# The last two attention units' outputs written by GpSimd into the output projection's input buffer, and 26 instead of 30 products kept behind attention

## The edit

GpSimd writes the results of units 62 and 63 (DIRECT and the one after it) into blocks 6 and 7 of the projection's input buffer of chunk 7, in place of OTT; they have no store and no load. The store that the chunk's load needs is that of unit 61, and the load brings six blocks in place of eight. The first product of tile 28 waits for GpSimd's counter at its blocks 6 and 7. Attention is paced over four more heavy entries: left is 26 in place of 30.

```diff
--- before.py
+++ after.py
@@ -284,6 +284,12 @@
 
 
 HEAVY = ("q", "k", "v", "f", "p")
+DIRECT = NUNIT - 2
+
+
+def loaded_by(i):
+
+    return min(HPN * i + HPN, DIRECT) - 1
 
 
 def step_cols(k):
@@ -326,7 +332,7 @@
     heavy = [e[0] in HEAVY for e in other]
     first = other.index(("v", 3, 1))
     end = len(other) - 1
-    left = 30
+    left = 26
     while left:
         left -= heavy[end]
         end -= 1
@@ -366,7 +372,7 @@
 
     for n, e in enumerate(other):
         if e[0] == "ol":
-            while HPN * e[1] + HPN - 1 not in stored:
+            while loaded_by(e[1]) not in stored:
                 if ends:
                     spread()
                 elif stores:
@@ -817,8 +823,11 @@
                     e.wait_ge(v_oe, u + 1)
                     if u >= 2:
                         e.wait_ge(d_os[u % 2], 16 * (u // 2))
-                    e.tensor_tensor(OTT[:, u % 2, :], OS[:, u % 2, :], RR[:, u % 2, :],
-                                    ALU.mult).then_inc(g_ot, 1)
+                    if u == DIRECT:
+
+                        filled(e, ("p", 4 * (NCHUNK - 3) + 3, 1))
+                    to = OTT[:, u % 2, :] if u < DIRECT else otc(NCHUNK - 1)[:, u % HPN, :]
+                    e.tensor_tensor(to, OS[:, u % 2, :], RR[:, u % 2, :], ALU.mult).then_inc(g_ot, 1)
 
         G_CONST = 16
 
@@ -892,21 +901,22 @@
                     e.wait_ge(v_a[l], n + 1)
                     e.dma_start_transpose(out=x, in_=XN[:, XNUSE[("a", l, n)] % NXN, :]).then_inc(
                         d_t[TDMA[en][0]], 16)
-                elif en[0] == "os":
+                elif en[0] == "os" and en[1] < DIRECT:
                     u = en[1]
                     e.wait_ge(g_ot, u + 1)
                     e.dma_start(out=od[u // HPN, u % HPN], in_=OTT[:, u % 2, :]).then_inc(d_os[u % 2], 16)
                 elif en[0] == "ol":
                     i = en[1]
-                    u = i * HPN + HPN - 1
+                    u = loaded_by(i)
                     e.wait_ge(d_os[u % 2], 16 * (u // 2 + 1))
                     e.wait_ge(d_os[(u - 1) % 2], 16 * ((u - 1) // 2 + 1))
                     if i >= 2:
                         filled(e, ("p", 4 * (i - 2) + 3, 1))
                     else:
                         filled(e, ("v", NTILE - 1, 1) if i else ("f", 0, NTILE - 1, 1))
-                    e.dma_start(out=otc(i),
-                                in_=od[i].rearrange("h p f -> p h f")).then_inc(d_ol[i % 2], 16)
+                    hps = u - i * HPN + 1
+                    e.dma_start(out=otc(i)[:, 0:hps, :],
+                                in_=od[i, 0:hps].rearrange("h p f -> p h f")).then_inc(d_ol[i % 2], 16)
                 elif en[0] == "xl":
                     m = en[1]
                     b, use = x_home(m)
@@ -1031,6 +1041,8 @@
                         a = XT2[:, i % 2, dc, t * 128:(t + 1) * 128]
                         b = WQKV[:, 2, dc, h * 512:(h + 1) * 512]
                     elif kind == "p":
+                        if n == NTILE - 4 and h == 0 and dc >= DIRECT % HPN:
+                            e.wait_ge(g_ot, NUNIT + dc - HPN + 1)
                         a = otc(i)[:, dc, t * 128:(t + 1) * 128]
                         b = WP[:, dc, h * 512:(h + 1) * 512]
                     else:
```

## The program it belongs to

```python
x = x + 0.5 * ffn(layernorm(x))        # top-2 gate of 7, shared + expert product
x = x + attention(layernorm(x))
x = x + 0.5 * ffn(layernorm(x))

def attention(x):                      # 16 heads of 64, causal
    q = (x @ Wq.T + bq); k = (x @ Wk.T + bk); v = (x @ Wv.T + bv)   # split in heads
    att = softmax(where(causal, q @ k.T * scale, -inf))
    y = (att @ v).reshape(B, T, C)
    return y @ Wp.T + bp               # the output projection

def ffn(x):
    scores = softmax(x @ W_gate); w2 = top_k(scores, 2); w2 = w2 / w2.sum()
    return x @ W_shared.T + sum_of(w2) * (x @ W_expert.T) + bias
```

## Where the time went without the edit

| | before |
|---|---|
| median of 3 runs (lowest to highest) | 1275.39 us (1274.25 to 1278.98) |
| profiled execution: its own time | 1271.4 us |
| its span on the slowest core | 1269.8 us |
| TensorE busy / instructions | 1160.9 us (91%) / 9038 |
| VectorE, ScalarE, GpSimd busy | 755.5, 743.1, 444.6 us |
| granted TensorE clock, mean of cores | 0.979 to 0.984 |
| transfers od<-OTT | x64, 128.0 KB each, 3.1 us to landing |

### Profiler output for the unedited kernel

How to read it: one execution, slowest core, us unless ns; L and a number is a source line. 1 busy time by engine, 2 the same in 40 slices (tenths; PEclk the granted TensorE clock), 3 DMA queues, 4 the chain that set the end, 5 groups by cost and what they waited for, 6 DMA issues and landing times.

```text
span 1269.8 us, 28550 instructions; the slowest of 8 cores (1261.6 to 1269.8 us)
## 1 busy us (share of the span) xinstructions
PE 1160.9 (91%) x9038; PEld 434.3 (34%) x9038; DVE 755.5 (59%) x1366; ACT 743.1 (59%) x936; POOL 444.6 (35%) x310
## 2 busy tenths in 40 slices
PE   4779887997998999999899999999999999998987
PEld 2334332332332333333333333333333333333333
DVE  6674787777556455544645654556767564655555
ACT  3362133465666576777667556767666778776501
POOL 4422533245134204503421425434515061423242
PEclk9789899999999999999999999999999999999989
DMA  9979656597358437537443646756555664735152
GB/s 288 324 229 279 158 134 150 156 238 179 97 128 205 109 126 207 140 123 147 133 132 122 157 110 185 184 142 141 174 165 133 203 179 154 212 120 194 26 166 83
DMA packets 207302, 207.44 MB, mean 163 GB/s; under 512 B 127283, under 2 KB 172339, under 8 KB 207158
## 3 DMA queue, kind: packets, MB, share of 16 engines
q1 hardware_dynamic: 200256, 202.42, 58.6%
q10 hardware_dynamic: 6902, 3.20, 1.0%
HBM read 117.49 MB, written 67.11 MB: 145 GB/s over the span
## 4 chain that ended last, share of the span: by engine, by line
PE 69%; DVE 12%; issue 8%; DMA 4%; ACT 3%; SPq 3%; POOL 1%; DVEq 0%; ACTq 0%; POOLq 0%
PE PS L1039 42%; PE PS L983 10%; PE PS L960 10%; PE PS L991 4%; DVE PT L1226 2%; DVE BNS L1119 2%; DMA XC<-x 1%; PE PS L1103 1%; ACT PT L1338 1%; SPq L893 1%; DVE XN L1148 1%; DVE VST L1201 1%; DVE ATT L1226 1%; DVE QKS L1190 1%; DVE XC L1175 1%
## 5 line engine op out<-in xcount | busy, mean ns | idle before, releaser
L1338 ACT ACTIVATE PT<-PS,MB 128x1024 bf16<-128x1024 f32 (+3 forms) x428 | 401.4, 989 | 150.4 <-PE PS L960 150.2
L1039 PE MATMUL PS<-XT,WQKV 128*128 128x512 bf16 x1024 | 246.5, 386 | 8.4 <-DVE QKS L1190 3.5
L1039 PE MATMUL PS<-WF,XT 128*128 128x512 bf16 x1024 | 247.7, 387 | 3.4 <-DVE VST L1201 2.8
L813 POOL TENSOR_TENSOR SQ<-QKS 128x512 bf16<-128x512 bf16 x128 | 147.3, 1155 | 285.7 <-DVE QKS L1190 256.1
L1338 ACT ACTIVATE ATT<-PS,MB 128x1024 bf16<-128x1024 f32 x212 | 193.8, 965 | 63.3 <-PE PS L960 62.4
L820 POOL TENSOR_TENSOR OTT<-OS,RR 128x512 bf16<-128x512 f32 x64 | 82.2, 1284 | 378.9 <-ACT RR L1349 378.7
L960 PE MATMUL PS<-ATT 64*128 64x512 bf16 (+3 forms) x1280 | 180.3, 350 | 4.5 <-ACT PT L1338 3.5
L795 POOL TENSOR_TENSOR XC<-XC,BF 128x1024 f32<-128x1024 f32 x48 | 106.3, 2217 | 103.8 <-DVE XN L1148 103.8
L1039 PEld LDWEIGHTS PS<-XT,WQKV 128*128 128x128 bf16 x1024 | 92.1, 99 | 146.3 <-issue 53.9
L1039 PEld LDWEIGHTS PS<-WF,XT 128*128 128x128 bf16 x1024 | 92.7, 99 | 141.5 <-issue 49.9
L983 PE MATMUL PS<-PT,ATT 128*32 128x512 bf16 (+3 forms) x1712 | 119.6, 356 | 16.4 <-DVE PT L1226 16.3
(11 more groups left out here) (104 smaller groups left out, 1050.9 us busy)
## 6 DMA issues: line engine op xcount, KB each, us to landing
XC<-x SPq DMA_DIRECT2D x30, 512.0 KB, 7.3
x1d<-XC SPq DMA_DIRECT2D x30, 512.0 KB, 4.7
XC<-x1d SPq DMA_DIRECT2D x18, 512.0 KB, 8.2
out<-XC SPq DMA_DIRECT2D x18, 512.0 KB, 3.3
ATT<-qd SPq DMA_DIRECT2D x64, 128.0 KB, 3.6
od<-OTT SPq DMA_DIRECT2D x64, 128.0 KB, 3.1
ATT<-kd SPq DMA_DIRECT2D x16, 512.0 KB, 5.7
ATT<-vd SPq DMA_DIRECT2D x16, 512.0 KB, 6.5
```

What stands on the lines that cost most here:

```text
L813: e.tensor_tensor(SQ[:, m % 8, :], q, q, ALU.mult).then_inc(g_sq, 1)
L1039: m = e.matmul(sbank(en), a, b, start=(dc == 0), stop=(dc == DCN - 1))
L1338: e.activation(ptile(k)[:, 2 * m:2 * m + 2, off:512], PS[:, S_BANK + 2 * m:S_BANK + 2 * m + 2, off:512], AF.Exp, bias=MB[:, u // HPN, hp % ...
```

## On the chip

New time over old: 0.9945, so faster.

| | before | after |
|---|---|---|
| median (lowest to highest) | 1277.16 us (1273.0 to 1409.97, 8 runs) | 1267.93 us (1265.58 to 1274.56, 8 runs) |
| profiled execution: its own time | 1271.4 us | 1270.53 us |
| its span on the slowest core | 1269.8 us (core 3) | 1269.0 us (core 7) |
| TensorE busy | 1160.9 us | 1156.3 us |
| transfers od<-OTT | x64 | x62 |

The ratio is 0.9945, 95% interval 0.9918 to 0.9972: 7.0 us less at 1275.6 us (the median of all 26 executions of the kernel before), with an interval of 3.6 to 10.5 us less. A few executions had one die disturbed and far longer (the 1409.97 us is one); ratios leave them out.

A forecast was written before the change was run, and what follows sets the result against it. TensorE was taken to bound the kernel where the change acts. Removing 3.85 us of gap and 2.92 us of low clock, 6.8 us in all, gave 1275.4 - 6.8 = 1268.6 us, taken as 1268.8, range 1265 to 1274.

The forecast's parts named there:

- the gap hangs on a serial chain and nothing replaces it: Ahead of tile 28: GpSimd's last-unit work, its store (2.25 us) and eight-block load (7.99 us) hold TensorE up 3.85 us.
- the load of six blocks: Chunk 7's load, depending on unit 61: issued about 1210 us, 7.99 us long, landing near 1218, ahead of 1221.2.
- GpSimd's last product: End of attention: 1.23 us product behind two additions ended at 1218.60, ready near 1219.9, before block 7's read about 1222.7.
- gap and clock: Around tile 28: 3.85 us of TensorE idle and 2.92 us of low clock over 32 products go, 6.8 us in all.
- the pacing: Over attention: four more entries move its end back by up to 7.0 us of TensorE's time, at a 0.2 us cost.
- the turns in two PSUM banks: In attention: four more entries must share two PSUM banks, so 1268.8 us is taken in place of 1268.6.

## Review

### Why the prediction was right, and where its sum was not

**The outcome and its main cause.** The kernel became 7.0 us faster (ratio 0.9945, 0.9918 to 0.9972); 1268.8 us was forecast, 1267.93 measured. The main cause is that the output of attention's last unit no longer goes to memory and back before tile 28's projection. Before, TensorE stood still there for 3.17 us on the mean of eight cores and ran at a low clock after it, so that tile 28 to the end took 43.66 us; afterwards the idle time is nothing and the end takes 41.89 us. With the direct write alone the kernel was 4.6 us faster. With the whole change, but the load made to wait so that 3.88 us of idle time came back, it lost 4.5 us again and tile 28 to the end took 43.63 us. Keeping 26 instead of 30 entries (of eight matmuls each) behind attention is a second, smaller cause: alone it gave 2.3 us.

**The step that held: the gap hangs on a serial chain and nothing replaces it.** The prediction said that the load of six blocks, no longer tied to the last unit, would land about 3 us early and that GpSimd's last product would be ready in time. With the direct write alone the load landed 2.9 us ahead of tile 28 on the mean of the cores; with the whole change it took 5.4 us in place of the 7.99 that were taken over from eight blocks, and landed 4.8 us ahead, 4.1 on the slowest core. There the product was ready 5.5 us before tile 28 began. The Trainium skill, "DMA: Bandwidth & Descriptors", section "Anatomy of one DMA", gives a fixed cost of about 2 us for a transfer through GpSimd's queue whatever its size. The stores here went through SyncE's, so no run shows it; the last unit's 128 KB store landed 1.7 to 2.3 us after its issue before the change, while the median of all 64 such stores was 3.1 us.

**The terms mis-sized: gap and clock.** The prediction let 3.85 us of gap and 2.92 us of low clock go, 6.8 in all, as read from the one core that the page of the profile shows. The kernel's cores differ: the gap was 2.32 to 4.22 us, the lengthening behind it none on one core, 1.5 to 1.9 us on five, and 2.8 and 2.9 on two. The means are 3.17 and 1.77, 4.9 in all, and the direct write alone measured 4.6. Which core is the slowest changes from run to run by the work ahead of the gap (in the profile before, TensorE ran dry at 1215.6 to 1223.6 us on its eight cores), and the slowest core is not by rule the one with the largest gap, so the mean is the better estimate.

**The term missing: the pacing.** The prediction gave keeping 26 in place of 30 entries behind attention a cost of 0.2 us, for the turns in two PSUM banks. That alone, with everything still through memory, made the kernel 2.3 us faster (ratio 0.9982, 0.9968 to 0.9997); the stretch from about 320 us to tile 26 fell from 901.7 to 900.0 us, and the gap and the low clock behind it took 1.5 us less, since the clock fell on two cores in place of seven. On top of the direct write, where gap and low clock are gone in any case, the pacing still gave 2.4 us by the mean spans, of which the profiles show 1.4 in that stretch. In the other direction, with 34, the kernel took 8.0 us more although the gap ahead of tile 28 and the low clock behind it were gone: the stretch ahead of them took 13.9 us more, with a wait of 2.37 us for a transposed input near its end and a low clock behind that wait on six cores. So the mechanism was right, but that 1268.8 came within a microsecond was luck: a gap and clock sized 2 us too high stood beside a pacing sized 2.5 us too low.

**What the prediction overlooked on GpSimd.** It saw that the last product would come behind two additions and end near 1219.9. That queue cleared by itself: with attention ending 6.4 us later against the work behind it, GpSimd had finished its additions and did the division 0.3 us after its input was ready, where before the division had waited 7.65 us on every core (on core 0 its input was ready at 1204.49 and it started at 1212.14). Moving attention back delayed the end of the division by only 1.3 us on the mean, the store and the load behind it took 1.5 us less, and so the pacing alone did not widen the gap (2.95 us, 3.17 before).

**Left open.** What inside attention makes the pacing worth 1.4 to 1.7 us in the profiles. It is not fewer waits of TensorE: their sum over the stretch is 39.7 us before and after, with those on ScalarE's results down from 3.6 to 2.3 us and those on VectorE's up from 32.8 to 34.1; its busy time fell by 1.5 us. Nor is it the clock alone: TensorE spent 6.0 us of the stretch at the low clock both with the direct write alone and with the pacing alone, though these two stretches differ by 1.6 us.

### What to carry to other kernels

When a store and a load through memory stand between the last result of one stage and the first use in the next, look at the idle time of the bounding engine there on every core and at the clock of the products behind it; what a direct write is worth is the mean of both, and here no gain of it was seen where a wait was put back (ratio 0.998 with it, 0.9982 with no direct write). Hiding the same wait by squeezing the stage ahead of it can cost more than it gives: with 34 entries kept behind attention, and no direct write, 14 us were lost for 5 gained. Try each half of a two-part change by itself; here the part that looked like an accessory gave a third of the gain.

### What the hardware showed that was not expected

The low clock does not follow every gap of the same length. In the kernel before, core 1 stood still for 3.44 us and its clock stayed up, while core 0 stood still for 2.32 us and its next products took 8.75 us in place of 7.07. Core 1, then core 0 with its weight loads (PEld), which stand 0.427 us apart (six steps in 2.56 us; two of the rows):

```profile
1227.03 7.07 PE L1039 MATMUL PS<-WP,WQKV 128*128 128x512 bf16 x32 [3.44 <-DMA WQKV<-od]
```

```profile
1222.98 8.75 PE L1039 MATMUL PS<-WP,WQKV 128*128 128x512 bf16 x31 [2.32 <-DMA WQKV<-od]
...
1223.66 0.15 PEld L1039 LDWEIGHTS PS<-WP,WQKV 128*128 128x128 bf16 x1 [0.28 <-issue]
...
1226.22 0.15 PEld L1039 LDWEIGHTS PS<-WP,WQKV 128*128 128x128 bf16 x1 [0.28 <-issue]
```

The busy row of core 1 before, with the gap inside it (PE busy 6.56 us of 10, granted clock 1.00):

```profile
1220.00:1230.00 10.00, 6.56 (x31) 2.84 (x30) 3.06 (x5) 0.00 (x0) 1.00 (x1) 1.00 0.93 294
```

Over the profiles with a gap of 2.3 to 4.2 us, the clock fell to the lower of its two levels on 7 of 8 cores before, on 7 of 8 with the wait put back (3.8 to 4.0 us), and on 2 of 8 with the pacing alone (2.7 to 3.6 us). With 34, behind the wait of 2.2 to 2.7 us for the transposed input, it fell on 6 of 8. The length of the gap alone does not tell which. The Trainium skill, "TensorE: Matmul & The Clock Gate", Part 1, names two states of the clock gate, one that passes half of the pulses and one that passes all, and says that the number of products at the low clock at a kernel's start differs between runs of the same kernel. The trace agrees on the first: 512 columns in 0.427 us are 1.2 GHz. For the second no run here looks at a kernel's start; what the traces show is a scatter behind a gap, with nothing lost on one core of the kernel before, 1.5 to 1.9 us on five and 2.8 or 2.9 on two.
